# Attention scores of two units in four quarters of the matmul array, with a ring of four PSUM banks

### Which function is being tuned?

```python
# 32 sequences of 56 rows x 128; context of 1500 rows x 128 for each; 16 heads of 8
x = x + _L0_attn_ref(_layernorm(x), ...)                # linear attention
x = x + _L0_xattn_ref(_layernorm(x), ctx, ctx, ...)     # cross attention, layer 0
x = x + _L0_ffn_ref(_layernorm(x), ...)                 # 8 experts, top 2
x = x + _L1_attn_ref(_layernorm(x), ...)                # retention
x = x + _L1_xattn_ref(_layernorm(x), ctx, ctx, ...)     # cross attention, layer 1
x = x + _L1_ffn_ref(_layernorm(x), ...)                 # GELU feed forward

# the cross attention of layer 0 (layer 1 scales by 1/sqrt(8) instead)
q = (query @ Wq.T + bq).reshape(B, Lq, HEADS, HEAD_DIM).transpose(0, 2, 1, 3)
k = (key @ Wk.T + bk).reshape(B, Lk, HEADS, HEAD_DIM).transpose(0, 2, 1, 3)
v = (value @ Wv.T + bv).reshape(B, Lk, HEADS, HEAD_DIM).transpose(0, 2, 1, 3)
energy = jnp.einsum('bhqd,bhkd->bhqk', q, k) / jnp.sqrt(jnp.float32(E))
attn = jax.nn.softmax(energy, axis=-1)
out = jnp.einsum('bhqk,bhkd->bhqd', attn, v)
out = out.transpose(0, 2, 1, 3).reshape(B, Lq, E)
return out @ Wo.T + bo
```

### Which lines change?

- The scores of two units over 500 keys are now one group of four matmuls: each head of each unit has its own contraction of 64 rows and its own 64 output columns, and the four take the four quarters of the 128 x 128 array. The two units go to two neighbouring PSUM banks. An element has 12 such groups in place of 24 matmuls.
- In the stack every feature has eight partitions: two spare slots that hold ones (three of them meet the three parts of the maximum) and six products. The contraction is 128 rows in the turned scores. A constant matrix `twist` puts the maxima of the crossed quarters back in order.
- VectorE takes the maxima of both banks in one instruction over 128 partitions x 2 x 500, 12 an element, where it took 16 (two for a unit).
- Scores, projected pieces and the spread denominators share a ring of four banks; there is no bank kept for pieces.
- Every engine's order in an element is written out anew, with a semaphore for each kind of operation, and value projections belong to the element itself. ScalarE copies the rows of a pair's maxima in two copies in place of one.
- Key parts are placed by 12 DMAs an element, each from its part in place of copies from rows already stacked; the bytes are the same.

```diff
-Q_FIRST, Q_AGAIN = (0, 3, 5), ((1, 0), (2, 0), (4, 3))
 Q_STEPS = 4 * CHUNKS
 STACK = len(K_PARTS)
-K_MOVES = 3
-SR = STACK * UD
-MR = 3
-LAG = 4
-PIECES = (("K", 0, 2, True), ("K", 1, 3, True), ("K", 2, 4, True), ("V", 0, 6, False), ("V", 1, 7, True), ("V", 2, 7, False))
-LEAD = 9
-LAYER_PIECES = 2 * KC * B
+K_USES = [K_PARTS.count(i) for i in range(3)]
+SLOTS = 8
+SPARE = SLOTS - STACK
+HR = HD * SLOTS
+MROWS = HR // 2 + 1
+DOUBLES = (slice(0, 2), slice(2, 4))
...
-        kstack = sb("kstack", SR + MR, 2, UNITS, KEYS, dtype=BF16)
-        qall = sb("qall", SR, UNITS, ROWS, dtype=BF16)
-        qstack = [sb(f"qstack{p}", SR + MR, UNITS, 2, N, dtype=BF16) for p in range(2)]
+        kstack = sb("kstack", D, 2, UNITS, KEYS, dtype=BF16)
+        qall = sb("qall", D, UNITS, ROWS, dtype=BF16)
+        qroom = [sb(f"qstack{p}", D, UNITS * UW + HR - N, dtype=BF16) for p in range(2)]
+        qstack = [q[:, :UNITS * UW].rearrange("p (u s q) -> p u s q", u=UNITS, s=2) for q in qroom]
...
-        ps = [ctx.enter_context(nc.psum_tensor(f"ps{p}", [D, 3, 512], F32)) for p in range(2)]
-        pw = ctx.enter_context(nc.psum_tensor("pw", [D, 2, 512], F32))
-        scores, turned_scores = ps
-        pv_sums = pw[:, 0, :2 * UW].rearrange("p (r q) -> p r q", r=2)
-        max_rows = pw[SR:SR + MR, 0, 2 * UW:4 * UW].rearrange("p (u q) -> p u q", u=2)
-        piece_bank = pw[:, 1, :]
-        den_bank = pw[:, 1, :UW].rearrange("p (r q) -> p r q", r=2)
+        placing = room(D, UNITS * 3 * D // 2).bitcast(BF16).rearrange("p (u r) -> p u r", u=UNITS)
+        ring = ctx.enter_context(nc.psum_tensor("ring", [D, 4, 512], F32))
+        turned_scores = ctx.enter_context(nc.psum_tensor("turned", [D, 3, 512], F32))
+        sums = ctx.enter_context(nc.psum_tensor("sums", [D, 512], F32))
+        pv_sums = sums[:, :2 * UW].rearrange("p (r q) -> p r q", r=2)
+        max_rows = sums[0:MROWS, 2 * UW:4 * UW].rearrange("p (u q) -> p u q", u=2)
...
+            def place(half, i, bp):
+                of_half = slice(half * D // 2, (half + 1) * D // 2)
+                for r in range(STACK):
+                    if K_PARTS[r] == i:
+                        sp.dma_start(kstack[slot_rows(r), bp, half * HALF:(half + 1) * HALF, :], kpart[i][of_half, :]
+                                     ).then_inc(S[f"k_placed{half}{i}"], 16)
...
-                def score(g, h, n):
-                    for j in range(KC):
-                        if j != 1 and n is not None:
-                            pe.wait_ge(S["max_done"], 2 * n - 1 + j // 2)
-                        r = mm(scores[0:UW, j, :KCW], qstack[h][0:SR, g, :, :], kstack[0:SR, h, g, j * KCW:(j + 1) * KCW],
-                               start=True, stop=True)
-                        if j:
-                            r.then_inc(S["s_ready"], 1)
...
+                def score(i, j, h, banks):
+                    pe.nop(nofuse=True)
+                    for u in range(2):
+                        for s in range(2):
+                            rows, of_pair = slice(s * HR, (s + 1) * HR), 2 * i + u
+                            columns, at = (2 * of_pair + s) * N, (s + u) % 2 * HR
+                            r = mm(ring[at:at + HR, banks.start + u, :KCW], qroom[h][rows, columns:columns + HR],
+                                   kstack[rows, h, of_pair, j * KCW:(j + 1) * KCW], start=True, stop=True)
+                    r.then_inc(S[f"s_ready{i}{j}"], 1)
+                def turned_score(u, h):
                     for kt in range(KT):
                         r = mm(turned_scores[0:KW, kt // TPC, kt % TPC * UW:(kt % TPC + 1) * UW],
-                               kstack[:, h, g, AT[kt]:AT[kt] + KW], qstack[h][:, g, :, :], start=True, stop=True)
-                    r.then_inc(S["st_ready"], 1)
-                def turn_max(pair, i, first=False):
-                    pe.wait_ge(S["max_parts"], pair + 1)
-                    if not first:
-                        pe.wait_ge(S["rows_done"], pair)
+                               kstack[:, h, u, AT[kt]:AT[kt] + KW], qstack[h][:, u, :, :], start=True, stop=True)
+                    r.then_inc(S[f"st_ready{u}"], 1)
+                def turn_max(i):
                     for u in range(2):
-                        r = mm(max_rows[:, u, :], mpart[:, 2 * i + u, :], ident16[:], start=True, stop=True)
-                    r.then_inc(S["rows_ready"], 1)
-                def weigh_values(hp, r, half):
+                        r = mm(max_rows[:, u, :], mpart[:, 2 * i + u, :], twist16[:, u, :], start=True, stop=True)
+                    r.then_inc(S[f"rows_ready{i}"], 1)
...
-                def body(it, first, last):
-                    for k16 in range(2 * UNITS):
-                        h, g = divmod(k16, UNITS)
-                        local = 2 * it + h
-                        b = B * layer + local
-                        n = UNITS * b + g
-                        before = not (first and h == 0)
-                        if g == 0:
-                            pe.wait_ge(S["q_stack"], b + 1)
-                        if g % HALF == 0:
-                            pe.wait_ge(S[f"k_stack{g // HALF}"], 16 * K_MOVES * (b + 1))
-                        score(g, h, None if first and k16 == 0 else n)
-                        here = pieces(layer, it, h, last)
-                        if g in (3, 7) and not (first and k16 < 3):
-                            if g == 7 and before:
-                                pe.wait_ge(S["outs_done"], b)
-                            turn_max(PAIR * b + (g - 3) // 2, (g - 3) // 2, first and k16 == 3)
-                        def project_pieces(early):
-                            for kind, j, i in slot_pieces(g, early, last, h):
-                                if i == 0 and not first:
-                                    pe.wait_ge(S["pv_done"], b - 1)
-                                if kind == "K" and j == 0:
-                                    pe.wait_ge(S[f"ctx_in{h}"], 16 * (PAIRS * layer + it + 2))
-                                project_piece(layer, kind, j, h if kind == "K" else 1 - h, here + i)
-                        project_pieces(True)
-                        if not (first and k16 < LAG):
-                            turned_score(n - LAG, PAIR * b + (g - LAG) // 2, (k16 - LAG) % 16, first and k16 == LAG)
-                        if g == 0 and not first:
-                            spread_sums(b - 2, here)
-                        if before and g in (0, 1):
-                            if g == 0:
-                                pe.wait_ge(S["exp_done"], UNITS * b - HALF)
-                            weigh_values(1 - h, 0, g)
-                        if before and g in (4, 5):
-                            if g == 4:
-                                pe.wait_ge(S["exp_done"], UNITS * b)
-                            weigh_values(1 - h, 1, g - 4)
-                        if g in (1, 5) and not (first and k16 < 3):
-                            turn_max(PAIR * b + (g - 3) // 2, (g - 3) // 2 % PAIR)
-                        project_pieces(False)
-                pair_loop(pe, body)
...
+                def element(it, h):
+                    local = 2 * it + h
+                    b = B * layer + local
+                    if live(local, 0):
+                        if live(local, -1):
+                            pe.wait_ge(S["max_done32"], b)
+                        keys_placed(pe, 0, 0, b + 1)
+                        keys_placed(pe, 0, 1, b + 1)
+                        keys_placed(pe, 0, 2, b + 1)
+                        pe.wait_ge(S["q_stack"], b + 1)
+                        score(0, 0, h, DOUBLES[1])
+                    if live(local, -1):
+                        pe.wait_ge(S["exp_done1"], b)
+                        turned_score(2, 1 - h)
+                    if live(local, 0):
+                        if live(local, -1):
+                            pe.wait_ge(S["max_done30"], b)
+                        project_v(0, h, 0)
+                    if live(local, -1):
+                        if live(local, -2):
+                            pe.wait_ge(S["outs_done"], b - 1)
+                        turn_max(2)
+                    if live(local, -2):
+                        if live(local, 0):
+                            pe.wait_ge(S["max_done00"], b + 1)
+                        if tail(local) and live(local, -2):
+                            pe.wait_ge(S["outs_done"], b - 1)
+                        if tail(local) and live(local, -1):
+                            pe.wait_ge(S["max_done32"], b)
+                        spread_sums(2)
+                    if live(local, -1):
+                        pe.wait_ge(S["exp_done2"], b)
+                        turned_score(3, 1 - h)
+                    if live(local, 0):
+                        pe.wait_ge(S["v_done0"], b + 1)
+                        score(0, 1, h, DOUBLES[0])
+                        pe.wait_ge(S["max_done00"], b + 1)
```

(197 more changed lines are left out.)

492 lines of the change are left out of this document (236 added, 256 removed).

### What does the profiler show before the change?

One profiled execution on the slowest core, in us unless ns is written; L12 is line 12 of the kernel. 1 busy time (PEld: TensorE's weight loads), 2 busy tenths in 40 slices (PEclk: granted clock), 3 DMA queues, 4 the chain that ended last, 5 costly groups with the idle time before them and its releaser, 6 DMA issues.

```text
span 1998.0 us, 59528 instructions
## 1 busy us (share of the span) xinstructions
PE 1839.8 (92%) x23936; PEld 1293.9 (65%) x23936; DVE 1320.3 (66%) x2536; ACT 1131.4 (57%) x1521; POOL 879.9 (44%) x357
## 2 busy tenths in 40 slices
PE   6968899999999999996898867999999999999988
PEld 4736677777777777764343535777777777777763
DVE  4754677777777777773233445777777777777752
ACT  2125576666666666662333234667666666666653
POOL 4145365555555555520000353555655555555500
PEclk8878899999999999997899978999999999999999
DMA  2047777777777777640000066777767777767610
GB/s 83 0 80 123 128 133 142 128 136 129 133 130 140 127 128 139 129 102 1 0 0 31 4 117 122 132 132 127 135 136 133 128 137 130 136 132 136 124 36 19
DMA packets 60230, 207.66 MB, mean 104 GB/s; under 512 B 16137, under 2 KB 19089, under 8 KB 53777
## 3 DMA queue, kind: packets, MB, share of 16 engines
q1 hardware_dynamic: 60176, 206.90, 55.0%
HBM read 54.35 MB, written 0.92 MB: 28 GB/s over the span
## 4 chain that ended last, share of the span: by engine, by line
PE 76%; ACT 6%; DMA 6%; issue 5%; DVE 4%; SPq 2%; POOL 1%; ACTq 0%; POOLq 0%; DVEq 0%; PEldq 0%
PE pw L502 15%; PE ps L471 14%; PE ps L484 13%; PE pw L447 9%; PE pw L451 8%; DMA ctx_room<-ctxT_dram 5%; ACT v L747 4%; PE pw L629 3%; PE ps L641 3%; PE pw L512 1%; PE pw L494 1%; ACT pT L765 1%; PE ps L378 1%; DVE pT L894 1%; SPq L311 1%
## 5 line engine op out<-in xcount | busy, mean ns | idle before, releaser
L984 DVE TENSOR_REDUCE bankmax<-ps 112x1 f32<-112x1000 f32 (+1 forms) x1024 | 913.5, 934 | 381.1 <-PE ps L471 353.9
L765 ACT ACTIVATE pT<-ps 128x1344 f32<-128x1344 f32 x512 | 660.9, 1291 | 300.6 <-PE ps L484 300.2
L484 PEld LDWEIGHTS ps<-qstack,kstack 99*128 99x128 bf16 x6144 | 350.2, 98 | 175.8 <-ACT pT L765 75.3
L471 PE MATMUL ps<-kstack,qstack 96*112 96x500 bf16 x1536 | 432.1, 390 | 26.8 <-DVE bankmax L984 26.3
L484 PE MATMUL ps<-qstack,kstack 99*128 99x112 bf16 x6144 | 391.9, 214 | 11.2 <-ACT pT L765 10.6
L502 PE MATMUL pw<-pT,v 128*32 128x112 f32 x12288 | 354.2, 264 | 2.8 <-ACT pT L765 2.8
L502 PEld LDWEIGHTS pw<-pT,v 128*32 128x32 f32 x12288 | 292.0, 111 | 27.1 <-ACT pT L765 3.1
L1144 POOL TENSOR_TENSOR kroom<-kT,w_zero 128x1500 bf16<-128x1500 f32 x64 | 171.9, 2686 | 304.5 <-DMA kstack<-kroom 272.6
L1131 POOL TENSOR_TENSOR qstack<-qall,w_mask 96x896 bf16<-96x896 f32 (+1 forms) x64 | 107.3, 1676 | 362.4 <-PE ps L484 344.8
L471 PEld LDWEIGHTS ps<-kstack,qstack 96*112 96x112 bf16 x1536 | 169.4, 132 | 127.1 <-DVE bankmax L984 43.7
L451 PE MATMUL pw<-w_c_wv,ctx_room 128*128 128x128 f32 x1536 | 221.9, 288 | 12.5 <-ACT v L747 2.7
(11 more groups left out here) (166 smaller groups left out, 1383.8 us busy)
## 6 DMA issues: line engine op xcount, KB each, us to landing
kstack<-kroom SPq DMA_DIRECT2D x384, 187.5 KB, 6.0
ctx_room<-ctxT_dram SPq DMA_DIRECT2D x64, 750.0 KB, 6.3
kstack<-kstack SPq DMA_DIRECT2D x128, 375.0 KB, 5.8
kstack<-kstack SPq DMA_DIRECT2D x128, 187.5 KB, 4.2
qall<-cT SPq DMA_DIRECT2D x48, 42.0 KB, 3.6
qall<-qall SPq DMA_DIRECT2D x6, 336.0 KB, 10.6
kroom<-m_w_dram SPq DMA_DIRECT2D x1, 1024.0 KB
ctx_room<-m_w_dram SPq DMA_DIRECT2D x1, 1024.0 KB
```

What stands on the lines that cost most here:

```text
L471: r = mm(scores[0:UW, j, :KCW], qstack[h][0:SR, g, :, :], kstack[0:SR, h, g, j * KCW:(j + 1) * KCW], start=True, stop=True)
L484: r = mm(turned_scores[0:KW, kt // TPC, kt % TPC * UW:(kt % TPC + 1) * UW], kstack[:, h, g, AT[kt]:AT[kt] + KW], qstack[h][:, g, :, :], st ...
L765: nc.scalar.activation(pT[:, :, g * UW:(g + 1) * UW].rearrange("p (j t) q -> p j t q", j=KC), turned_scores[0:KW, :, :TPC * UW].rearrange( ...
L984: V.tensor_reduce(bankmax[:, k16:k16 + 1, j], scores[0:UW, 2 * j:2 + j, :KCW], AX.XY, ALU.max).then_inc(S["max_done"], 1)
```

### How fast was the old version?

| | before |
|---|---|
| time, median of 3 | 1999.4 us (1997.76 to 2005.73) |
| profiled execution, its own time | 1999.79 us |
| profiled execution, span | 1998.0 us |
| mean granted TensorE clock | 0.955 |
| TensorE matmul busy | 1839.8 us (92%) |
| TensorE weight loads busy (overlap matmuls) | 1293.9 us (65%) |
| VectorE busy | 1320.3 us (66%) |
| ScalarE busy | 1131.4 us (57%) |
| GpSimd busy | 879.9 us (44%) |
| chain that ended last: TensorE | 76% of the span |

### What happened to the run time?

New time over old: 0.958, so faster.

| | before | after |
|---|---|---|
| time, median | 1998.58 us (4 runs, 1991.09 to 2005.73) | 1915.32 us (4 runs, 1911.68 to 1915.56) |
| ratio | | 0.958, 95% interval 0.9542 to 0.9617 |
| span of the profiled execution | 1998.0 us | 1913.6 us |
| TensorE matmul busy | 1839.8 us | 1767.7 us |
| VectorE busy | 1320.3 us | 1306.6 us |

What follows compares the result with a forecast made beforehand. TensorE was taken to bound the long middle stretches; shorter scores take 1.4 to 1.8 us from each 23.4 us element, some 100 us over 64 elements, giving 1900 us, range 1835 to 1975.

Steps and rivals of the forecast that it cites:

- TensorE sets the loop: Long middle stretches: TensorE is the bound, 729.2 of 760 us busy in the first attention layer, VectorE at 562.8.
- The quarters overlap: Score groups: four quarter matmuls run side by side; fully overlapped, a group takes 0.23 us, 2.7 us an element.
- The rival, quarters one after another: Scores: quarters do not overlap, 11.0 us an element, 5.6 us more, about 2350 us; chance of slower 0.11.
- The price of a group: Score groups of four quarters: estimated 0.30 to 0.33 us each, 3.6 to 4.0 us an element, before 5.4.
- The rest of TensorE's stream keeps its size: TensorE's work other than scores stays unchanged, so 1.4 to 1.8 us an element leave.
- Waits of half a microsecond an element: Loop, new order: VectorE and ScalarE stay under 21.8 us an element, leaving waits of only about half a microsecond.
- inside the spread: The expected waits of about half a microsecond an element lie within the spread of the group estimate.
- The size of the loop's term: Attention loops: about 21.8 us an element remain, and 64 elements give some 100 us.
- The sum: Loop: an element of 23.4 us loses 1.4 to 1.8 us, about 21.8 remain, 64 elements give some 100 us.
- DMA share: DMA bytes unchanged, share 69% before and 74% after.

### Why was the prediction right in its cause, and which of its steps missed?

**The main cause.** The four quarter matmuls of a group run side by side, so scores take less of TensorE, the engine that bounds the loop. With the quarters alone undone (two matmuls over the whole array in a group, all else as changed) the kernel took 1983.3 us, where the changed one took 1915.3 and the kernel before 1998.6. Of the 84.4 us between the two profiled spans, 68.8 belong to the quarters and 15.6 to everything else together. The division of the sums comes once an element; from its first to its last start in each layer, the two loops were 73.9 us longer with the quarters undone, at a granted clock of 0.99 to 1.00 with and without them.

**TensorE sets the loop: right.** Halving the data of every maximum, which took 388 us of work off VectorE, made the changed kernel only 22 us faster, and those were mostly TensorE's waits (0.40 to 0.02 us an element). VectorE's work was forecast at about 17 us an element and was 17.4 (389.2 us busy in 500, 22.4 us an element); ScalarE's at about 16.8 and was 17.0:

```profile
250.00:750.00 500.00, 491.06 (x8407) 347.31 (x8404) 389.24 (x697) 378.98 (x562) 296.14 (x113) 1.00 0.57 135
```

(PE, PEld, DVE, ACT and POOL busy; clock, DMA share, GB/s.)

**The quarters overlap: right.** Four records of 396 ns lie within 0.41 us. The rival, quarters one after another at about 2350 us, is refuted by that alone. The Trainium skill's "TensorEngine Tiling (Array Packing)", under "Key Properties", says that different tiles can load weights and multiply in parallel; the trace agrees, for quarters that share rows as well as columns: the four loads of 103 ns and the four matmuls all start at 409.6 us.

**The price of a group: right in kind, just above its range.** Forecast 0.30 to 0.33 us from start to next start, measured 0.34; scores went from 5.58 to 3.92 us an element, 1.7 us, where 1.4 to 1.8 was forecast.

**"The rest of TensorE's stream keeps its size": missed.** It grew. Twelve turned matmuls take 0.69 us up to a quarter group's start and 0.59 up to a whole-array score; a value projection 1.16 in place of 1.06, key projections 1.03 in place of 0.94. So an element pays about 0.1 us before seven of its 12 groups (four follow value matmuls, which take 1.29 us with and without quarters, and one follows another group of its kind), beside the 0.12 us inside (0.335 less the 0.215 that a second group of four costs when it follows directly). Against the kernel with quarters undone, turned scores, value and key projections grew by 0.27, 0.21 and 0.19 us, 0.67 us an element; 0.07 us of the value projections' part is gone where the maxima are halved (1.09 in place of 1.16 us), so it seems to belong to the wait behind them. The same 0.1 us stands in the kernel before between turned scores and value matmuls (0.69 us, where 0.59 leads to a score), also a change of tile form. The Trainium skill's same page and section says that a change of tiling mode, unlike one of tile alone, drains the engine. The trace agrees in that the steps beside a change of form are longer, by about 0.1 us on entering from the whole array and 0.12 us on leaving; it does not show the drain itself.

**Waits of half a microsecond an element, "inside the spread": right in size.** TensorE idles 0.40 us an element. Counted by stretches over 0.15 us the kernel before idled 0.21, counted in full 0.39, so the waits hardly grew.

**The size of the loop's term: missed.** The sum went from 23.4 us an element, less 1.6, to 21.8, and 64 elements gave 100 us. In eight elements of the trace the period went from 23.2 to 22.4 us, 0.84 less, and the 62 distances between first and last divisions gave 42.8 us. Besides the longer steps beside the quarters, the rewritten order was taken as neutral; with the quarters undone the period was 23.6 us, so order, ring, double-bank maxima and placement together cost the loop 0.4 us an element, and no run says which of them.

**What the sum left out: the starts of the layers.** They gave 41.4 us (23.0 and 18.4), about as much as the loop. The first maximum starts at 129.2 us in place of 138.1 (to 215 us, before and after):

```profile
L984 DVE TENSOR_REDUCE bankmax<-ps x39: 666/1192/1200, 138.1 to 214.8; 112x1 f32<-112x1000 f32 x20, 112x1 f32<-112x500 f32 x19
L1045 DVE TENSOR_REDUCE bankmax<-ring x41: 1190/1200/1202, 129.2 to 213.8; 128x2 f32<-128x1000 f32 x41
```

Of this lead, 1.9 us are there when the layer's first projection starts (123.06 us in place of 124.95). For the rest, in the kernel before, TensorE's three value projections of 124.95 to 130 us stand ahead of the first score, and in the new order behind it. By the first division the lead has grown to 23.0 us. These are the windows from 120 us to the first division, before and after (PE, PEld, DVE, ACT and POOL busy; clock, DMA share, GB/s):

```profile
120.00:208.20 88.20, 65.51 (x578) 40.74 (x576) 38.07 (x76) 36.58 (x52) 39.26 (x15) 0.75 0.64 115
120.00:185.20 65.20, 50.71 (x536) 31.35 (x534) 34.70 (x62) 33.85 (x52) 33.07 (x13) 0.84 0.57 134
```

Of the 23.0 us, 8.2 are TensorE's idle time and 14.8 its busy time, and the granted clock was higher. At two levels, 1.2 and 2.4 GHz, a mean of 0.75 means about 44 us at the lower one and 0.84 about 21 us, while the time at the full clock is 44 us in both: fewer gaps and more time at full clock came together, and no run separates the two. Undoing the quarters left this gain in place (25.0 and 21.6 us); putting the queries in place by 6 DMAs a layer in place of 27, in the old kernel, gave 9 us of it. How the other 32 us divide among order, ring, double-bank maxima and key placement is open. All these splits come from one trace of each kernel, and 13 executions of the kernel before, in one series, ran from 1987.8 to 2007.2 us, at granted clocks from 0.963 to 0.952, so single parts are uncertain by several us. So the predicted 1900 us was near the 1915 by two misses that offset: the loop gave less than half of its share, and the starts, which the sum had at nothing, gave most of the difference back.

**DMA share: missed.** Forecast 74%, from the same bytes in less time; from 250 to 750 us it was 57% at 135 GB/s, where the kernel before had 72% at 133 GB/s:

```profile
250.00:750.00 500.00, 492.53 (x7629) 365.94 (x7628) 383.21 (x760) 342.90 (x453) 284.23 (x109) 1.00 0.72 133
```

The DMA packets of the big queue took 44.6% of the engines' span where they had taken 55.0%, for 207.07 MB and 206.90 MB. The layout of the key stack and the source of its copies changed together, and no run separates them or tells what the lower share is worth.

### What carries over to other kernels?

Where TensorE bounds a loop and a matmul has a block-diagonal operand, quarters of the array do the work of two full matmuls in about the time of one (0.215 us for a group that follows its like, against 0.45 us for two full matmuls); count the change of tile form on both sides of each group, about 0.1 us each here, and put groups of one form next to each other: the second of two cost 0.215 us against 0.335 plus what its neighbour lost. Price a rewritten order separately for the loop and for its start and end: here all but the quarters cost 31 us in the loops and gave 47 us at the starts. The first and last start of an instruction that comes once an element give that split from a trace.

### What did the runs show of the hardware that was not expected?

- Issuing every group of quarter matmuls twice cost 327 us, and only 165 us of it are the matmuls at their step of 0.215 us. With 96 more matmuls and weight loads an element, the instruction queue moved 4.01 MB in place of 0.69 MB, and in most loop bodies of two elements TensorE stalled, for up to 4.7 us, with nothing to wait for that the profile shows, 122 us in all. After one such stall the granted clock was 0.50 for the next 5 us and the eight quarter matmuls took 1.05 us in place of 0.62; over the run it was 0.942, against 0.965. That the length of the code is the cause is inferred from the instruction queue.
- The copies of the key stack kept the DMA engines busy for less time at the same bytes (44.6% of the span where it had been 55.0%), though packets were more (80160 where there had been 60176). The layout of the key stack and the source of its copies changed together.
